# Expert tiles of 64 rows in two column groups of TensorE, in a vision tower's mixture-of-experts stage

## The edit

Tiles have 64 rows and not 128, so an expert's slots begin at a multiple of 64. In the up stage the rows are now stationary (64 columns of the array) and the weights move, 256 columns at a time; two column groups of the array, which write partitions 0 to 63 and 64 to 127 of one PSUM bank, take the two halves of the hidden features. ScalarE and VectorE copy the product to SBUF, TensorE turns it in four 128 by 128 transposes, and ScalarE and VectorE take bias and relu from there. In the down stage the groups share out the contraction: each sums four of the eight blocks, ScalarE copies one half to SBUF and VectorE adds the other to it. The loop over experts is written out sixteen times, GpSimd issues the later weight loads, and the tile counts come from one reduction on VectorE and not from a sum of matmuls.

```diff
-TILES = EXPERTS + (PAIRS - EXPERTS) // P
-AHEAD = 1
-SLOTS = (TILES + AHEAD + 1) * P
+MT = 64
+TILES = EXPERTS + (PAIRS - EXPERTS) // MT
+SLOTS = (TILES + 2) * MT
...
-        hid = keym[:, 0:HB * P].rearrange("p (m n) -> p m n", m=HB)
+        up = late[:, 0:HIDDEN // 2]
+        upT = late[:, HIDDEN // 2:HIDDEN].rearrange("p (m n) -> p m n", m=HB)
...
-        xs = sb("xs", [P, AHEAD + 1, D])
-        ysb = sb("ysb", [P, D])
-        zeros = ysb[:, :]
+        xs = sb("xs", [MT, D])
+        xT = sb("xT", [P, DB, MT])
+        ysb = sb("ysb", [MT, D])
+        yhalf = sb("yhalf", [MT, D])
+        zeros = sb("zeros", [P, D])
...
-        xs_bank, up_bank_a, up_bank_b, y_bank = bank[2], bank[3], bank[0], bank[6]
+        xs_bank, y_bank, up_banks, turn_banks = bank[2], bank[6], bank[3:5], (bank[0], bank[1], bank[5], bank[7])
...
+            def load_rows(i):
+                sp.dma_start(xs[:, :], slot_rows[bass.ds(i * MT, MT), :]).then_inc(xs_in, 16)
+
+            def store_rows(i):
+                sp.dma_start(slot_rows[bass.ds(i * MT, MT), :], ysb[:, :]).then_inc(y_out, 16)
 
             sp.wait_ge(scattered, 2 * RT * 16)
-            for j in range(AHEAD):
-                sp.dma_start(xs[:, j, :], slot_rows[j * P:(j + 1) * P, :]).then_inc(xs_first[j], 16)
-            sp.dma_start(xs[:, AHEAD, :], slot_rows[AHEAD * P:(AHEAD + 1) * P, :]).then_inc(xs_in, 16)
+            load_rows(0)
+            sp.wait_ge(xs_turned, 1)
+            load_rows(1)
             sp.wait_ge(slots_ready, 2)
-
-            def expert(e, u, following):
-
-                first, end = tiles_of(sp, e)
-                with sp.Fori(first, end) as j:
-                    sp.wait_ge(xs_turned, j + (AHEAD + 1))
-                    sp.dma_start(xs[:, AHEAD, :], slot_rows[bass.ds((j + (AHEAD + 1)) * P, P), :]).then_inc(xs_in, 16)
-                    sp.wait_ge(y_ready, j + 1)
-                    sp.dma_start(slot_rows[bass.ds(j * P, P), :], ysb[:, :]).then_inc(y_out, 16)
-                if following is not None:
-                    sp.dma_start(wexp[:, u, :], experts[bass.ds(following, 1)].rearrange("o p c -> (o p) c")
-                                 ).then_inc(w_in[u], 16)
-                return end
-
-            with sp.Fori(0, EXPERTS // RING - 1) as g:
-                for u in range(RING):
-                    expert(g * RING + u, u, g * RING + (RING + u))
-            for u in range(RING):
-                end = expert(EXPERTS - RING + u, u, None)
-            sp.wait_ge(xs_in, end * 16 + 16)
+            _, total = tiles_of(sp, EXPERTS - 1)
+            with sp.Fori(0, total) as i:
+                sp.wait_ge(xs_turned, i + 2)
+                load_rows(i + 2)
+                sp.wait_ge(y_ready, i + 2)
+                store_rows(i)
+            sp.wait_ge(xs_in, total * 16 + 32)
...
-            _, end = tiles_of(pool, EXPERTS - 1)
+            for e in range(EXPERTS):
+                _, end = tiles_of(pool, e)
+                if e + RING < EXPERTS:
+                    pool.wait_ge(down, end)
+                    pool.sem_inc(slot_free, 1)
+                    pool.wait_ge(slot_free, e + 1)
+                    nc.gpsimd.dma_start(wexp[:, e % RING, :], experts[e + RING]).then_inc(w_next[e % RING], 16)
...
-            def every(k):
-
-                return over[:, k:k + 1].to_broadcast([EXPERTS, P])
-
-            for k in range(LIMITS):
-                mm = nc.tensor.matmul(b, every(k), slots16b[:, :], start=False, stop=k == LIMITS - 1)
-            mm.then_inc(v_full, 1)
-
-            linear(("starts",), fill(("starts",))[:, 0:EXPERTS + 1], [every(k) for k in range(LIMITS)],
-                   [tri16b[:, :]] * LIMITS)
+            every = tiles[:, 0:1].to_broadcast([EXPERTS, P])
+            nc.tensor.matmul(b, every, slots16b[:, :], start=False, stop=True).then_inc(v_full, 1)
+
+            linear(("starts",), fill(("starts",))[:, 0:EXPERTS + 1], [every], [tri16b[:, :]])
...
-            def turn(rows, j):
-
+            def turn(i):
+
+                pe.wait_ge(xs_in, i * 16 + 16)
+                pe.sem_inc(xs_seen, 1)
                 for k in range(DB):
-                    mm = nc.tensor.transpose(xs_bank[:, k * P:(k + 1) * P], rows[:, k * P:(k + 1) * P], ident)
+                    mm = nc.tensor.transpose(xs_bank[:, k * MT:(k + 1) * MT], xs[:, k * P:(k + 1) * P],
+                                             ident[0:MT, 0:MT])
                 mm.then_inc(xs_turned, 1)
 
-            for j in range(AHEAD):
-                pe.wait_ge(xs_first[j], 16)
-                if j:
-                    pe.wait_ge(xs_copied, j)
-                turn(xs[:, j, :], j)
+            half, quarter, blocks = HIDDEN // 2, HIDDEN // 4, HB // 2
+
+            def expand(i, w1, q):
+
+                for k in range(DB):
+                    for g in range(2):
+                        mm = nc.tensor.matmul(up_banks[q][g * MT:(g + 1) * MT, 0:quarter], xT[:, k, :],
+                                              w1[:, k, g * half + q * quarter:g * half + (q + 1) * quarter],
+                                              start=k == 0, stop=k == DB - 1)
+                mm.then_inc(up_done, 1)
+
+            def turn_up(i, q):
+
+                pe.wait_ge(up_copied[q], i + 1)
+                for b in range(2 * q, 2 * q + 2):
+                    nc.tensor.transpose(turn_banks[b][:, 0:P], up[:, b * P:(b + 1) * P], ident
+                                        ).then_inc(up_turned, 1)
+
+            def contract(i, w2):
+
+                for b in range(blocks):
+                    pe.wait_ge(relued[b], i + 1)
+                    for g in range(2):
+                        m = g * blocks + b
+                        mm = nc.tensor.matmul(y_bank[g * MT:(g + 1) * MT, 0:D], upT[:, m, :], w2[:, m, :],
+                                              start=b == 0, stop=b == blocks - 1)
+                mm.then_inc(down, 1)
+
+            turn(0)
             pe.wait_ge(slots_ready, 2)
-            with pe.Fori(0, EXPERTS // RING) as g:
-                for u in range(RING):
-                    w1 = wexp[:, u, 0:DB * HIDDEN].rearrange("p (k n) -> p k n", k=DB)
-                    w2 = wexp[:, u, DB * HIDDEN:DB * HIDDEN + HB * D].rearrange("p (m n) -> p m n", m=HB)
-                    first, end = tiles_of(pe, g * RING + u)
-                    with pe.Fori(first, end) as j:
-                        pe.wait_ge(w_in[u], g * 16 + 16)
-
-
-                        pe.wait_ge(xs_copied, j + 1)
-                        for up_bank, full, m0 in ((up_bank_a, up_a, 0), (up_bank_b, up_b, 4)):
-                            for i in range(4):
-                                m = m0 + i
-                                for k in range(DB):
-                                    mm = nc.tensor.matmul(
-                                        up_bank[:, i * P:(i + 1) * P], w1[:, k, m * P:(m + 1) * P],
-                                        xsT[:, bass.ds(j, 1), k, :].rearrange("p j n -> p (j n)"),
-                                        start=k == 0, stop=k == DB - 1)
-                            mm.then_inc(full, 1)
-                        pe.wait_ge(xs_in, j * 16 + 16)
-                        pe.wait_ge(xs_copied, j + AHEAD)
-                        turn(xs[:, AHEAD, :], j)
-
-                        pe.wait_ge(relu_a, j + 1)
-                        for m in range(HB):
-                            if m == HB // 2:
-                                pe.wait_ge(relu_b, j + 1)
-                            mm = nc.tensor.matmul(y_bank[:, 0:D], hid[:, m, :], w2[:, m, :],
-                                                  start=m == 0, stop=m == HB - 1)
-                        mm.then_inc(down, 1)
+            for e in range(EXPERTS):
+                w1 = wexp[:, e % RING, 0:DB * HIDDEN].rearrange("p (k n) -> p k n", k=DB)
+                w2 = wexp[:, e % RING, DB * HIDDEN:DB * HIDDEN + HB * D].rearrange("p (m n) -> p m n", m=HB)
+                first, end = tiles_of(pe, e)
+                if e < RING:
+                    pe.wait_ge(w_in[e], 16)
+                else:
+                    pe.wait_ge(w_next[e % RING], e // RING * 16)
+                with pe.Fori(first, end) as i:
+                    pe.wait_ge(xs_copied, i + 1)
+                    expand(i, w1, 0)
+                    expand(i, w1, 1)
+                    turn_up(i, 0)
+                    turn(i + 1)
+                    turn_up(i, 1)
+                    pe.wait_ge(y_ready, i + 1)
+                    contract(i, w2)
...
-            with act.Fori(0, EXPERTS // RING) as g:
-                for u in range(RING):
-                    b1 = wexp[:, u, WCOLS - HB:WCOLS]
-                    first, end = tiles_of(act, g * RING + u)
-                    with act.Fori(first, end) as j:
-                        act.wait_ge(up_a, j + 1)
-                        for i in range(4):
-                            r = nc.scalar.activation(hid[:, i, :], up_bank_a[:, i * P:(i + 1) * P], ACT.Relu,
```

(133 more changed lines are left out.)

## What the kernel has to compute

```python
def _L1_ffn_ref(tensor, Wr, br, W1, b1, W2, b2):
    logits = jnp.einsum('bsd,de->bse', tensor, Wr) + br
    probs = jax.nn.softmax(logits, axis=-1)
    topv, topi = jax.lax.top_k(probs, NUM_SELECTED)
    gate = jnp.sum(jax.nn.one_hot(topi, NUM_BANKS, dtype=tensor.dtype) * topv[..., None], axis=-2)
    h = jax.nn.relu(jnp.einsum('bsd,edh->bseh', tensor, W1) + b1)   # 256 -> 1024
    y = jnp.einsum('bseh,ehm->bsem', h, W2) + b2                    # 1024 -> 256
    out = jnp.einsum('bse,bsem->bsm', gate, y)
    return out
```

## The kernel as it stood

| | |
|---|---|
| time, median of 3 runs | 383.63 us (383.63 to 384.78) |
| span of the profiled execution | 379.5 us |
| the three runs, beside that span | 384.78, 383.63 and 383.63 us |
| TensorE matmul busy | 333.6 us (88%) |
| ScalarE, VectorE busy | 114.9 us, 141.8 us |
| granted clock, mean over the span | 0.930 |
| up products (L850), TensorE busy | 74.3 us |
| down products (L863), TensorE busy | 68.7 us |
| copy of the result by ScalarE (L1010) | 19 times, 384 ns each |
| copy of the turned rows by VectorE (L1290) | 413 ns each |
| expert weights, issue to landing | 16 times, 2052 KB, 9.0 us |

### One profiled run, no edit

The page is one execution under the profiler, slowest core; times in us unless marked ns, Lnnn a source line. Parts: engine busy times, 40 slices in busy tenths (PEclk is TensorE's granted clock), DMA queues, the critical chain, the costliest instruction groups (busy, mean ns, idle before and its releaser), DMA issues.

```text
span 379.5 us, 5979 instructions
## 1 busy us (share of the span) xinstructions
PE 333.6 (88%) x1929; PEld 269.9 (71%) x1930; DVE 141.8 (37%) x332; ACT 114.9 (30%) x309; POOL 58.9 (16%) x67
## 2 busy tenths in 40 slices
PE   5999899999999999999954499999999999999700
PEld 3766677666666777777833499989999999899600
DVE  0204967988747652434162012111311211131122
ACT  1013276977742331443240021122122212211100
POOL 0000215344440020410027000000000000000072
PEclk9999998999999999999865589999999999999955
DMA  7993000000189600000002118887438846850142
GB/s 256 386 422 128 0 0 3 1 2 2 35 360 405 242 2 0 0 2 0 0 19 102 37 43 307 328 329 272 138 152 282 306 187 248 304 223 28 41 105 87
DMA packets 17196, 54.85 MB, mean 145 GB/s; under 512 B 1900, under 2 KB 12762, under 8 KB 14874
## 3 DMA queue, kind: packets, MB, share of 16 engines
q1 hardware_dynamic: 16218, 52.20, 37.5%
q0 software_dynamic: 960, 2.43, 2.2%
HBM read 46.77 MB, written 7.85 MB: 144 GB/s over the span
## 4 chain that ended last, share of the span: by engine, by line
PE 74%; DMA 7%; DVE 6%; POOL 5%; issue 4%; ACT 1%; SPq 0%; POOLq 0%; ACTq 0%; DVEq 0%
PE bank L484 21%; PE bank L850 17%; PE bank L863 15%; PE bank L598 4%; DMA xs<-slot_rows 4%; PE bank L636 3%; DVE rstd L1040 3%; PE bank L622 2%; POOL spec L450 2%; PE bank L714 2%; POOL slot_rows L439 2%; PE bank L527 2%; PE bank L595 2%; PE bank L827 2%; DMA spec<-in_spec_c 1%
## 5 line engine op out<-in xcount | busy, mean ns | idle before, releaser
L850 PEld LDWEIGHTS bank<-late,wexp 128*128 128x128 f32 x608 | 73.4, 198 | 4.3 <-issue 3.5
L850 PE MATMUL bank<-late,wexp 128*128 x608 | 74.3, 282 | 2.0 <-issue 1.7
L863 PE MATMUL bank<-wexp,keym 128*128 128x256 f32 x304 | 68.7, 379 | 0.0
L1304 DVE TENSOR_SCALAR keym<-bank,wexp 128x128 f32<-128x128 f32 x76 | 21.4, 344 | 114.6 <-PE bank L850 114.6
L863 PEld LDWEIGHTS bank<-wexp,keym 128*128 128x128 f32 x304 | 56.3, 190 | 6.9
L1005 ACT ACTIVATE keym<-bank,wexp 128x128 f32<-128x128 f32 x76 | 21.7, 369 | 48.0 <-PE bank L850 48.0
L450 POOL DMA_INDIRECT spec<-slot_rows,slot x10 | 9.5, 945 | 155.2 <-POOLq L446 152.4
L1010 ACT ACTIVATE ysb<-bank 128x256 f32<-128x256 f32 x19 | 7.3, 384 | 85.9 <-PE bank L863 85.9
L414 POOL TENSOR_TENSOR patchm<-patchm,rden 111x444 f32<-111x444 f32 (+1 forms) x24 | 20.2, 843 | 23.7 <-DVE rden L1124 23.6
L598 PE MATMUL bank<-wexp,cen 128*111 128x444 f32 (+1 forms) x48 | 21.0, 518 | 0.0
L1040 DVE RECIPROCAL rstd<-std 128x296 f32<-128x296 f32 x8 | 16.0, 2000 | 8.2 <-ACT std L884 8.2
(11 more groups left out here) (164 smaller groups left out, 444.8 us busy)
## 6 DMA issues: line engine op xcount, KB each, us to landing
wexp<-in_experts SPq DMA_DIRECT2D x16, 2052.0 KB, 9.0
slot_rows<-ysb SPq DMA_DIRECT2D x1, 3456.0 KB, 27.5
xs<-slot_rows SPq DMA_DIRECT2D x21, 128.0 KB, 5.8
slot_rows<-ysb SPq DMA_DIRECT2D x19, 128.0 KB, 2.3
patchm<-in_patches SPq DMA_DIRECT2D x2, 888.0 KB, 9.4
late<-in_inproj_w SPq DMA_DIRECT2D x1, 1024.0 KB
late<-in_conv_w SPq DMA_DIRECT2D x1, 1024.0 KB
spec<-in_spec_c SPq DMA_DIRECT2D x3, 256.0 KB, 4.4
```

The lines of the kernel that those rows point to most:

```text
L850: mm = nc.tensor.matmul(up_bank[:, i * P:(i + 1) * P], w1[:, k, m * P:(m + 1) * P], xsT[:, bass.ds(j, 1), k, :].rearrange("p j n -> p (j n)"),
L863: mm = nc.tensor.matmul(y_bank[:, 0:D], hid[:, m, :], w2[:, m, :], start=m == 0, stop=m == HB - 1)
L1304: r = nc.vector.tensor_scalar(hid[:, 4 + i, :], up_bank_b[:, i * P:(i + 1) * P], b1[:, 4 + i:5 + i], 0.0, ALU.add, ALU.max)
```

## A guess before measuring

TensorE was taken to bound the expert stage: 27 tiles x 5.1 = 138 us, about 5 us less than now, with under 1 us more saved by the shorter count and start products, giving 378 us, range 356 to 402 us.

## Timing with the edit

Run time went up by 11.2%.

The kernel takes 425.69 us (424.03 to 427.81, 4 runs) where it took 383.63 us: 1.112 times as long, with a 95% interval of 1.105 to 1.118.

A forecast was written before the change was run, and what follows sets the result against it.

The forecast's parts named there:

- just in time: Expert stage, row load: 64 KB, apart from the weights' queue, lands in 3 to 4 us, within the shorter tile.
- the adding of the two halves: Expert stage, combine by ScalarE and VectorE: lies beside the next tile's up products, so it should cost nothing.
- The tile count: Expert stage: 1184 pairs over 16 experts in 64-row tiles, estimated at 27 tiles (25 to 29).
- The overlap of the column groups: Up and down products: two alternating column groups run nearly two at a time.
- the 2.0 us of the sum: Up and down products of one tile: about 2.0 us each, 16 records of 256 columns in two column groups.
- The tile was forecast at 5.1 us: Expert stage: up and down about 2.0 us each, six transposes 0.55 us, perhaps 0.5 us stall and drain.
- slower case: Column groups overlap only as in attention: up and down 2.4 us each, 27 x 6.0 = 162 us; slower 0.35.
- late row loads: Expert stage, within the slower case: row loads landing late add a little to the tile.

## Afterwards

### Why the prediction was wrong

**The main cause.** The changed kernel lost its time to two small transfers with one buffer each, the store of a result and the load of the next rows, which in it landed only when a 2 MB weight load issued shortly before them was through: after 8.3 to 9.5 us for the store and 6.4 to 7.6 us for the rows, against 2.0 and 2.1 us otherwise. In the kernel before the row loads met the weights in the same way (5.5 to 7.3 us), but its tile of 7.24 us hid it: TensorE waited 0.2 us for rows in its whole stage. Its stores went out ahead of the weights. The new tile is 4.64 us and hides it no longer. With results and rows in places of their own, and all weights still loaded, the stage fell from 183.5 to 137.4 us, where it had been 143.2 us before the change.

**Where the cost shows.** Against the same kernel without its later weight loads (stage 136.5 us, kernel 377.2 us) the stage has 27.8 us more idle time of TensorE and 19.1 us more busy time, the latter because the granted clock drops to 0.51 behind the gaps, for 3.5 us behind the one looked at.

**Two waits side by side.** Taking away the wait for the store alone gave 413.0 us, taking away that for the rows alone left the stage at 179.3 us, and only both together brought it to 137.4 us. Both waits end nearly together, right behind the weight load, so either is enough to hold the loop. The 17.2 and 4.2 us of stage that the two edits brought singly add up to less than half of the 46.1 us that they brought together. The chain of waits that ended last names only the store within the stage.

**The step that failed.** The prediction said that the row load would land in 3 to 4 us, "just in time", since it was half as large and no longer in the queue of the weights. Half of that was right, 2.1 us, for loads with no weights ahead of them. With weights ahead it was 6.4 to 7.6 us, whatever the queue: with the weight loads put back into SyncE's queue behind the store, a row load took 6.9 us and the kernel 422.3 us. The prediction read the 5.8 us of the kernel before as a matter of size and of a shared queue; it was the rest of the weight load, for with none ahead the same 128 KB landed in 1.9 to 2.1 us. And the landing of the store had no term in the sum at all, and no reason was given for that. The prediction took the adding of the two halves to lie beside the next products, but VectorE may not overwrite the one result buffer until the store has landed, and that took up to 9.5 us.

**What was right.** The tile count, 27. The overlap of the column groups: 16 records of 256 columns take 1.95 us, as the 2.0 us of the sum, against 3.62 us for as many in the kernel before, a factor of 1.86; from their start to that of the next product it is 1.75 against 3.45 us, a factor of 1.97. The page TensorEngine Tiling (Array Packing) of the Trainium skill gives, in its overview, up to two times where a dimension of at most 64 lets the array be split in two. The trace agrees. The combining by ScalarE and VectorE lies beside the next up products and costs nothing while the store has landed: without the later weight loads TensorE waited for neither engine in the stage. The forecast of 378 us was that of a kernel without the collision, and the 377.2 us without the later weight loads come that close to it partly by luck. The tile was forecast at 5.1 us and is 4.64 us, which makes 12.4 us too much in 27 tiles; the start at a low clock and a first tile of each expert that is about 0.6 us later take 11.2 us, which the sum didn't have.

**The rival named.** The prediction's slower case, column groups that overlap only in part, at 402 us, gave the wrong reason: the groups overlap nearly fully. It had late row loads as "a little" on top; with the stores and the slow clock behind the stalls they make all of the growth of the stage.

### What to carry to other kernels

In a loop with one buffer for a small transfer, a tile can't be shorter than that transfer takes to land, and here that was the time behind the largest load ahead of it. Before a tile is made shorter, take the longest landing time of each small transfer in the loop, not the median, and give more room to each one that is longer than the new tile. Here a place for every tile did it; whether a second buffer is enough was not tried. If two waits end with the same event, removing one shows much less than it is worth; remove both before judging either.

### What the runs showed of the hardware that was not expected

- A 64 KB store on one queue, issued 0.53 us behind a 2 MB load on another, landed after 8.4 us instead of 2.0 us. The queue made no difference to the rows: a 64 KB load behind the 2 MB took 6.8 us with the weights in another queue and 6.9 us with them in its own.
- After 2.7 us of idle TensorE the granted clock was still 1.00 for 1 us, then 0.51 for 3.5 us, then 1.00 again. The slow stretches cost 19.1 us over the stage, nearly as much as the gaps themselves (27.8 us).
- Loading 25 MB of weights (twelve loads) beside the products cost the stage 0.9 us (137.4 against 136.5 us) once nothing small waited behind them.
